# All payload picks at the end of layer 0, and no gathers beside the network over all nodes

## The diff under test

Two constants of the program change. `PICKED` is the number of chunks whose payload is picked in layer 0, and `EARLY` the number of chunks whose own rows are gathered in the phase over all nodes. With 49 and 0 the ranges `range(g.PICKED, g.NCH)` and `chosen(g, g.EARLY)` are empty: GpSimd issues no gather in the phase over all nodes, the sync queue keeps nothing there, and the first spline stage gathers own rows for all 49 chunks and loads none.

```diff
@@ -2341,7 +2341,7 @@
     g.R1 = (N >> 8) + 2
     g.PADKEY = (g.R1 - 1) << 8
     g.CB = 12
-    g.PICKED, g.EARLY = 24, 32
+    g.PICKED, g.EARLY = 49, 0
     g.NPART = 125
     g.NPER = N // g.NPART
     assert g.NCH % 2 == 1 and g.NPER * g.NPART == N
```

## The program it belongs to

```python
edge_index = jnp.stack([src, dst])
h = jnp.maximum(_layernorm(x, axis=-1), 0.0)
x = x + _L0_gnn_ref(h, edge_index, ...)                 # softmax-weighted sum over edges, MLP
h = jnp.maximum(_layernorm(x, axis=-1), 0.0)
x = x + _L1_gnn_ref(h, ..., edge_index)                 # edge MLP with batch norms, sum
h = jnp.maximum(_layernorm(x, axis=-1), 0.0)
x = x + _L2_gnn_ref(h, edge_index, edge_attr_3, ...)    # two spline convolutions
h = jnp.maximum(_layernorm(x, axis=-1), 0.0)
x = x + _L3_gnn_ref(h, edge_attr_8, ..., edge_index)    # three rounds of messages
return x
```

## Baseline

| | |
|---|---|
| time, median of 3 runs | 7808.14 us (7802.61 to 7829.51) |
| the profiled execution | 7840.12 us, span 7838.4 us |
| GpSimd (POOL) busy | 5207.3 us, 66% |
| VectorE (DVE) busy | 4175.8 us, 53% |
| TensorE matmuls (PE) busy | 2785.7 us, 36% |
| ScalarE (ACT) busy | 1290.2 us, 16% |
| payload picks (`rows_b`) | 392 of 1027 ns |
| own rows beside all nodes (`nodes_ring`) | 256 of 1003 ns |
| own rows in the first spline stage (`c_ring`, `b_own`) | 136 of 977 ns |
| other rows in the first spline stage (`c_ring`, `b_other`) | 392 of 986 ns |

### One profiled run, no edit

The page is one execution under the profiler, slowest core; times in us unless marked ns, Lnnn a source line. Parts: engine busy times, 40 slices in busy tenths (PEclk is TensorE's granted clock), DMA queues, the critical chain, the costliest instruction groups (busy, mean ns, idle before and its releaser), DMA issues. The chain is left out here.

```text
span 7838.4 us, 39754 instructions
## 1 busy us (share of the span) xinstructions
PE 2785.7 (36%) x8711; PEld 1762.1 (22%) x8711; DVE 4175.8 (53%) x7182; ACT 1290.2 (16%) x2213; POOL 5207.3 (66%) x5107
## 2 busy tenths in 40 slices
PE   0101000005323300377745553775233365365222
PEld 0000000004211100133323332554232233233111
DVE  5898859921344600255558887778666422322311
ACT  0000000001111200376611110111244011011000
POOL 4777778877777277775567762663477476476477
PEclk9855555556555655698867776777555555555555
DMA  1111110013333000112222211221344222232111
GB/s 44 34 26 24 26 23 19 19 22 110 95 50 49 12 23 23 30 48 47 46 43 41 42 39 47 33 33 21 83 77 73 56 39 37 58 40 35 59 35 30
DMA packets 364620, 331.83 MB, mean 42 GB/s; under 512 B 115499, under 2 KB 339968, under 8 KB 363379
## 3 DMA queue, kind: packets, MB, share of 16 engines
q0 software_dynamic: 163072, 77.69, 11.5%
q1 hardware_dynamic: 199282, 249.37, 9.7%
q10 hardware_dynamic: 2048, 2.41, 0.1%
HBM read 173.11 MB, written 158.67 MB: 42 GB/s over the span
## 5 line engine op out<-in xcount | busy, mean ns | idle before, releaser
L917 POOL DMA_INDIRECT c_ring<-tab,QB x784 | 767.0, 978 | 613.7 <-POOLq L102 298.5
L917 POOL DMA_INDIRECT g_ring<-tab,QB x784 | 742.8, 947 | 420.3 <-issue 238.4
L917 POOL DMA_INDIRECT l_ring<-in_x_dram,a_own x392 | 529.8, 1352 | 131.0 <-issue 119.2
L1366 POOL DMA_INDIRECT nodes<-l1s_rowr,a_out x392 | 386.2, 985 | 264.1 <-DVE l1s_rowr L1382 144.9
L2035 POOL DMA_INDIRECT out_dram<-out_rowr,out_idxr x392 | 386.3, 985 | 221.8 <-issue 123.2
L1489 PE MATMUL c_psU<-spline,c_hzT 96*128 96x288 f32 x1568 | 514.6, 475 | 40.5 <-DVE c_V L1453 40.4
L917 POOL DMA_INDIRECT sort_ring<-in_x_dram,sort_raw x392 | 409.6, 1045 | 120.4 <-issue 119.2
L917 POOL DMA_INDIRECT rows_b<-b_edges,idx_b x392 | 402.7, 1027 | 130.5 <-issue 119.2
L917 POOL DMA_INDIRECT l_ring<-agg_tab,QA x392 | 401.1, 1023 | 130.2 <-issue 119.2
L917 POOL DMA_INDIRECT H<-xe_tab,idx_a x392 | 402.3, 1026 | 122.4 <-issue 118.9
L917 POOL DMA_INDIRECT c_ring<-nodes,b_other x392 | 386.7, 986 | 128.7 <-issue 118.6
(11 more groups left out here) (473 smaller groups left out, 8285.0 us busy)
## 6 DMA issues: line engine op xcount, KB each, us to landing
tab<-M SPq DMA_DIRECT2D x5, 6272.0 KB
nodes<-l_xout SPq DMA_DIRECT2D x40, 322.3 KB
nodes_x<-nodes SPq DMA_DIRECT2D x50, 257.8 KB
c_din<-dst_lin SPq DMA_DIRECT2D x98, 128.0 KB, 2.7
c_ring<-tab,QB POOLq DMA_INDIRECT x784
dst_lin<-c_yd SPq DMA_DIRECT2D x98, 128.0 KB, 2.7
g_din<-dst_lin SPq DMA_DIRECT2D x98, 128.0 KB, 2.9
g_ring<-tab,QB POOLq DMA_INDIRECT x784
```

What stands on the lines that cost most here:

```text
L917: pool.indirect_dma_start(out=ring[:, at + j, :], out_offset=None, in_=table, in_offset=bass.IndirectOffsetOnAxis(ap=idx[:, w:w + 1], axis ...
L1366: pool.indirect_dma_start(out=g.nodes2, out_offset=bass.IndirectOffsetOnAxis(ap=A.out[:, w:w + 1], axis=0), in_=rowr[k % NR][:, j, :], in_ ...
```

## Timing with the edit

The kernel now needs 7.0% more time.

The changed kernel takes 8367.46 us (median of 8 runs, 8346.5 to 8375.33) against 7824.31 us before (median of 8, 7802.61 to 7831.28): ratio 1.0698, 95% interval 1.0683 to 1.0712. It is slower by 543 us.

A forecast was written before the change was run, and what follows sets the result against it. The prediction took GpSimd's serial gathers to bound layer 0 and the first spline stage, and the TensorE, ScalarE, VectorE chain the node stage. 254 - 20 + 329 = +563 us on 7808 us gave 8371 us, range 8335 to 8405.

The forecast's parts named there:

- Layer 0, forecast +254 us: End of layer 0: 200 more picks lie wholly on the path at 1.27 us each, +254 us.
- The phase over all nodes, forecast -20 us: Stage over all nodes: rounds bound by the TensorE, ScalarE, VectorE chain; its end goes and contention falls, -20 us.
- 15 us for that end: End of the node stage: time from last output store (3976.32) to last own-row gather (3989.23) goes, 15 us.
- some microseconds that it added for less contention: Stage over all nodes: some microseconds saved by less contention, counted within the -20 us.
- The first spline stage, forecast +329 us: First spline stage: GpSimd waits for nothing but issue, so 256 own-row gathers at 1.285 us come on top, +329 us.
- the term of the tail: First spline stage: VectorE then has slack, and its tail stays.
- The sum: Whole kernel: 254 - 20 + 329 = +563 us on 7808 us, giving 8371 us.
- The strongest way to the other side: VectorE and transfers limit the spline stage, picks hide behind layer 0's stores; only 16 us count, 7792 us; faster 0.01.

## Afterwards

### Why the prediction was right, and where a step of it was off

The main cause: gathers of GpSimd that ran beside the network over all nodes cost nothing in its rounds, and were moved to two places where they set the time. Of the 543 us (539.5 us of span), 251.1 are 200 payload picks at layer 0's end and 305.4 are 256 own-row gathers in the first spline stage; 14.3 us come back at the end of the phase over all nodes. Moving the picks alone gave 8077.7 us, moving the own rows alone 8109.18 us, against 7829.22 before. The forecast was 8371 us, the measured time is 8367.46.

**Layer 0, forecast +254 us, measured +251.1.** The forecast took each of 200 picks at 1.27 us with nothing else running, since the last pick before the barrier stood alone. They took 1.26 us each on the average (251.1 / 200): 0.95 of GpSimd and 0.30 of issue for most.

**The phase over all nodes, forecast -20 us, measured -14.3.** The forecast said that a round is set by the chain of TensorE, ScalarE and VectorE, and that most of the ten microseconds more of the late rounds are VectorE's basis work, not the gathers. That the gathers are not the cause is shown: rounds without a gather kept their 50 or 51 and 61 or 62 us, and the time to the last output store went from 736.2 to 737.7 us. That the basis work is the cause no run isolates; the granted clock is lower in the late rounds too (0.83 or 0.84 against 0.94 or 0.95). Only the last gathers and stores behind the last output store went away: 15.8 us of the 23.3 there. The forecast's 15 us for that end was near, though it gave for it a store at 3976.32 and a gather at 3989.23, which are 12.9 us apart; the store of those rows, at 3991.6, makes it 15.3. The some microseconds that it added for less contention were not there. With the picks alone moved, GpSimd waited 419.8 us for stores in this phase and the phase kept its length: idle time of GpSimd there is worth nothing.

**The first spline stage, forecast +329 us, measured +305.4.** This step was mis-sized, and its reason was wrong for the kernel before. The prediction said that GpSimd set that stage, because it waited there for nothing but issue, and that VectorE's tail behind the last gather would stay. In fact VectorE was the slower of two nearly equal ones. It took a chunk each 14.11 us (4065.8 to 4700.8 us for 45 chunks) while GpSimd needed 13.88 us a chunk on the average (680.2 us for 528 gathers, over 49). Its 14.11 us are some 11.9 of work (584.65 / 49), 1.4 of waiting for TensorE and 0.4 for ScalarE, so the pace is that of VectorE with what it waits for. Data therefore lay ready: the last gather ended at 4679.9, and VectorE took its chunk up at 4700.8 only. Three lines of the timeline before show both (start us, us):

```profile
4065.84 0.17 DVE L1581 TENSOR_SCALAR QB<-c_ring 128x8 int32<-128x8 f32 x1
...
4678.84 1.02 POOL L917 DMA_INDIRECT c_ring<-nodes,b_other  x1 [0.30 <-issue]
...
4700.83 0.16 DVE L1581 TENSOR_SCALAR QB<-c_ring 128x8 int32<-128x8 f32 x1
```

And these show the last gather and the last chunk after:

```profile
5241.51 0.95 POOL L917 DMA_INDIRECT c_ring<-nodes,b_own  x1 [0.30 <-issue]
...
5243.90 0.17 DVE L1581 TENSOR_SCALAR QB<-c_ring 128x8 int32<-128x8 f32 x1 [6.61 <-DMA c_ring<-nodes,b_own]
```

From the end of the last gather to the first scan behind the stage it was 43.0 us and is 23.1 us. The gathers themselves went from 680.2 to 1005.7 us, +325.5, near the forecast of 329. Of that, 20 us were given back: the backlog of chunks that lay ready before VectorE took them up is gone. So the term of the tail was wrong, put at no change where it measured -20 us. After, a chunk comes each 20.54 us, which is 16 x 1.283: now GpSimd does set the stage. With 136 gathers fewer than before, the stage took 704.1 us, not the 548 us (723 less 136 x 1.285) of a stage set by GpSimd, and GpSimd waited 132.2 us for VectorE to free the ring; with 128 more it took 866.5 us in the one run. All four sizes fit the longer of VectorE's roughly 14.1 us a chunk and GpSimd's 1.283 us a gather, each with its start and tail.

The Trainium skill (Perfetto Trace Analysis, "Identifying the Most-Contended Engine") says that the engine with the highest occupancy is the most contended one and the first to optimize. The trace agrees for this stage: before, VectorE was busy 584.65 of 723.3 us and GpSimd 519.54; after, GpSimd 766.92 of 1028.7 and VectorE 587.25. How near the two were before, these busy times do not show: GpSimd's leaves out 160.1 us of issue, VectorE's 88.3 us of waits for TensorE and ScalarE. The same page of the Trainium skill (Perfetto Trace Analysis, "Optimization Strategy") says that where the most-contended engine changes over time, interleaving the regimes may help. This change is that advice undone, and the runs price it at 543 us.

**The sum** came out within 4 us by luck: the terms summed to +563 us against +543 measured, 20 us too many, and the median of before was 7808 us in the three runs at hand and 7824 in eight, 16 us too low.

**The strongest way to the other side** that the forecast named, VectorE and transfers as the limit of the spline stage and the added picks hidden, was true in one point: VectorE was the limit before, by 0.23 us a chunk. By an estimate from the 20 us of backlog that hides some 15 gathers (20 / 1.283), not 256. The picks hid nowhere.

### What to carry to other kernels

Price a move of work by the stage it goes to: ask there how far the engine that takes it is from setting the stage, in microseconds a chunk. An engine that never waits has not been shown to be the limit; look whether its consumer waits for it, chunk after chunk, and whether its results lie ready at the end of the stage (here 21 us before they were taken up). When two engines are nearly equal, added work on the faster one costs its full time less the backlog, the time for which its results lay ready before the slower one took them up (here 325.5 - 20 us).

### What was not expected of the hardware

The same program text of the rounds over all nodes ran at two speeds. In the one run with 16 instead of 32 chunks of own rows gathered beside it, the granted clock of TensorE (share of full speed, mean of the phase) was 0.90, against 0.85 before, and TensorE was busy 517.61 us for the same 1300 matmuls instead of 550.82; the phase took 728.7 us instead of 759.5, with VectorE and ScalarE at the same busy time within 2 us. The windows of the two, before first:

```profile
3240.10:3999.60 759.50, 550.82 (x1300) 248.04 (x1300) 415.09 (x763) 492.19 (x753) 462.97 (x455) 0.85 0.21 48
```

```profile
3236.70:3965.40 728.70, 517.61 (x1300) 227.11 (x1300) 413.53 (x763) 492.54 (x753) 330.26 (x327) 0.90 0.18 44
```

The end behind the last output store is about the same in both (23.3 and 19.3 us), so 26.8 of the 30.8 us lie in the rounds, where the clock was higher. In the later rounds the output stores followed each other each 58.0 us instead of 61.4. That the clock made the rounds shorter is likely but not shown by an experiment. The clock does not follow the number of gathers in the phase: with 0, 200, 256, 392 and 456 of them it was 0.85, 0.86, 0.85, 0.85 and 0.85, and 0.90 with 328. What raised it in that one run stays open, and so does whether it is behind the spread of the times before, which lie between 7800 and 7835 us.
